# A two-layer attention kernel: own tiles per attention, a ring of eight projection matrices, bias added in 32x32 tiles, new orders

## What was changed

Each attention gets its own `QT`, `QR`, `KM`, `KR`, `V`, `NM` and `MT`, and SA and CA their own `YT`. The projection matrices lie in a ring of eight slots, and SyncE loads each of the sixteen (256 KB) again in every batch. `PR` has four half slots in place of six. The bias step `mb` runs sixteen matmuls of 32x32 tiles in place of four of 128x128; the bias tables are stored with their rows rotated by groups of 32 for that. `NM` is bf16, and its turn `mt` is a bf16 matmul with the identity in place of a float32 transpose. The lists of all engines are in a new order, with other lags.

```diff
-N_GP, N_PAIR, N_SLOT = 4, 2, 6
+N_GP, N_PAIR, N_SLOT, N_RING = 4, 2, 4, 8
...
+def row_group(h):
+    return 2 * (h // 8) + h % 4 // 2
...
 PE_ORDER = """
-    v.SA/2 yt.ff/3 mb.SA.0/2 mx.SA.0/2 q.XA/1 k.XA/1 mb.SA.1/2 mx.SA.1/2 pv.ENC.0/1 f1.B.1/3 mb.SA.2/2 mx.SA.2/2
...
+    mx.SA.2/2 et.ff/2 pv.CA.1/3 f1.A.1/2 mb.SA.0/2 mx.SA.0/2 f1.A.0/2 o.CA.0/3 mt.SA/2 o.CA.1/3 st.SA.0/2 f2.A/2
...
 SP_ORDER = """
-    ldX/1 store/3 ldC/0 ldXT/0 ldCT/0
+    ldC/1 w.k.SA/1 ldX/1 w.o.ENC/1 w.q.SA/1 w.q.XA/0 w.v.SA/1 w.k.XA/0 w.o.CA/2 store/3 ldXT/0 ldCT/0 w.v.XA/0
+    w.k.CA/1 w.o.SA/1 w.k.ENC/0 w.q.ENC/0 w.o.XA/0 w.q.CA/1 w.v.ENC/0 w.v.CA/1
 """
...
-        w_sb = sb("w_sb", [P, 16, KC, D])
+        w_ring = sb("w_ring", [P, N_RING, KC, D])
...
-        QT = {c: sb("QT" + c, [P, KC, LQ]) for c in "AB"}
+        QT = {a: sb("QT_" + PRE[a], [P, KC, queries(a)]) for a in range(4)}
...
-        NM = {c: sb("NM" + c, [P, TQ, P]) for c in "AB"}
+        NM = {a: sb("NM_" + PRE[a], [P, query_tiles(a), P], BF16) for a in range(4)}
...
+                    if kind == "w":
+                        slot = matrix_slot(*s[1:])
+                        free = matrix_free(s, it)
...
+                        wait(sp, free)
+                        settle(sp)
+                        sp.dma_start(w_ring[:, slot].rearrange("p c n -> p (c n)"), wm[:, 4 * s[2] + "qkvo".index(s[1])]).then_inc(
+                            matrix_in[slot]["sem"][SP_LAG[s]], 16)
+                        continue
...
+                        settle(pe)
+                        for v in range(4):
+                            for g in range(4):
+                                r, q0, nq = 32 * ((v + g) % 4), 32 * v, min(32, nt - 32 * v)
...
-                            mm(o, identb[0:nt, 0:nt], bias, start=True, stop=False)
+                                mm(o, identb[r:r + nq, r:r + nq], bias, start=True, stop=False, tile_position=(r, q0))
...
-                        i = project(b_, w_sb[:, 4 * a], src_q, queries(a))
+                             matrix_ready(kind, a, seq), free)
+                        i = project(b_, matrix("q", a), src_q, queries(a))
...
-                            i = tr(b_[:, P * t:P * t + nt], NM[ch][0:nt, t, :], ident[0:nt, 0:nt])
+                            i = mm(b_[:, P * t:P * t + nt], NM[a][0:nt, t, :], identb[0:nt, 0:nt], start=True, stop=True)
```

More of the change, by code:

```diff
@@ L87 @@
-    o.CA.0/2 o.CA.1/2 yt.SA/1 mx.ENC.0/0 q.SA/1 mt.ENC/0 k.SA/1 st.ENC.0/0
+    mx.SA.2/2 et.ff/2 pv.CA.1/3 f1.A.1/2 mb.SA.0/2 mx.SA.0/2 f1.A.0/2 o.CA.0/3 mt.SA/2 o.CA.1/3 st.SA.0/2 f2.A/2
+    yt.ff/3 st.SA.1/2 v.XA/1 f1.B.0/3 mx.XA.0/1 mem/2 f1.B.1/3 mx.XA.1/1 k.CA/2 pv.SA.0/2 st.SA.2/2 f1.B.3/3
+    f1.B.2/3 mt.XA/1 pv.SA.1/2 st.XA.0/1 et.ENC/1 o.SA.0/2 o.SA.1/2 st.XA.1/1 pv.XA.0/1 k.ENC/1 q.ENC/1 yt.CA/2
+    pv.XA.1/1 mb.ENC.0/1 mx.ENC.0/1 o.XA.0/1 q.CA/2 o.XA.1/1 mt.ENC/1 v.ENC/1 st.ENC.0/1 f2.B.1/3 mb.CA.1/2
@@ L88 @@
+    mx.CA.1/2 f2.B.0/3 mb.CA.0/2 mx.CA.0/2 yt.SA/1 pv.ENC.0/1 v.CA/2 mt.CA/2 k.SA/1 st.CA.1/2 o.ENC/1 q.SA/1
+    st.CA.0/2 q.XA/0 k.XA/0 mb.SA.1/1 mx.SA.1/1 pv.CA.0/2 v.SA/1 mb.SA.2/1
 """
 ACT_ORDER = """
-    st.ENC.0.1/1 qr.SA/2 v.SA/2 st.ENC.0.0/1 yt.ff/3 k.XA/1 q.XA/1 f1.B.1/3 mt.SA/2 f1.B.3/3 f1.B.2/3 f1.B.0/3
-    st.SA.2.0/2 st.SA.2.1/2 st.SA.0.1/2 qr.XA/1 st.SA.1.1/2 st.SA.0.0/2 v.XA/1 st.SA.1.0/2 et.ff/1 k.CA/2
-    f1.A.0/1 mt.XA/1 v.CA/2 st.XA.0.1/1 st.XA.0.0/1 f1.A.1/1 yt.CA/2 st.XA.1.0/1 st.XA.1.1/1 q.CA/2 qr.CA/2
@@ L93 @@
-    mem/1 mt.CA/2 st.CA.0.0/2 st.CA.0.1/2 et.ENC/0 st.CA.1.1/2 st.CA.1.0/2 k.ENC/0 q.ENC/0 qr.ENC/0 yt.SA/1
-    v.ENC/0 mt.ENC/0 q.SA/1 k.SA/1
+    et.ff/2 f1.A.1/2 mt.SA/2 f1.A.0/2 yt.ff/3 st.SA.0.0/2 v.XA/1 st.SA.1.0/2 st.SA.0.1/2 f1.B.0/3 mem/2
+    st.SA.1.1/2 k.CA/2 f1.B.1/3 st.SA.2.1/2 st.SA.2.0/2 mt.XA/1 f1.B.2/3 f1.B.3/3 st.XA.0.0/1 st.XA.0.1/1
+    et.ENC/1 st.XA.1.0/1 st.XA.1.1/1 k.ENC/1 q.ENC/1 qr.ENC/1 yt.CA/2 q.CA/2 qr.CA/2 mt.ENC/1 v.ENC/1
+    st.ENC.0.1/1 st.ENC.0.0/1 yt.SA/1 v.CA/2 mt.CA/2 k.SA/1 q.SA/1 qr.SA/1 st.CA.1.0/2 st.CA.0.1/2 st.CA.0.0/2
@@ L95 @@
+    st.CA.1.1/2 q.XA/0 k.XA/0 qr.XA/0 v.SA/1
 """
 DVE_ORDER = """
[L97 to L100, removed]
@@ L101 @@
-    ln.E1/0 ln.L0/1 st.CA.0.0/2 st.CA.0.1/2 nx.L0/1 nx.E1/0 st.CA.1.1/2 st.CA.1.0/2 pv.CA.0/2 ln.D1/1 pv.CA.1/2
-    nx.D1/1 kr.ENC/0 o.CA/2 mx.ENC.0.1/0 mx.ENC.0.0/0 ln.D3/2 nx.D3/2
+    mx.SA.2.0/2 mx.SA.2.1/2 pv.CA.1/3 mx.SA.0.1/2 mx.SA.0.0/2 o.CA/3 ln.D3/3 st.SA.0.0/2 nx.D3/3 st.SA.0.1/2
+    f2.A/2 kr.XA/1 st.SA.1.0/2 st.SA.1.1/2 mx.XA.0.0/1 mx.XA.0.1/1 mx.XA.1.0/1 mx.XA.1.1/1 ln.E1/1 st.SA.2.1/2
+    st.SA.2.0/2 kr.CA/2 pv.SA.0/2 nx.E1/1 pv.SA.1/2 o.SA/2 ln.D2/2 nx.D2/2 pv.XA.0/1 kr.ENC/1 pv.XA.1/1
@@ L103 @@
+    mx.ENC.0.0/1 mx.ENC.0.1/1 o.XA/1 ln.L0/1 st.ENC.0.1/1 nx.L0/1 st.ENC.0.0/1 f2.B.1/3 ln.D1/1 mx.CA.1.0/2
+    mx.CA.1.1/2 nx.D1/1 f2.B.0/3 mx.CA.0.0/2 mx.CA.0.1/2 pv.ENC.0/1 st.CA.1.0/2 st.CA.1.1/2 o.ENC/1 kr.SA/1
+    ln.E2/1 st.CA.0.1/2 st.CA.0.0/2 nx.E2/1 mx.SA.1.0/1 mx.SA.1.1/1 pv.CA.0/2
 """
 POOL_ORDER = """
-    ln.E2/1 add.dec_ff2/3 add.sa_bo/2 add.xa_bo/1 ln.D2/2 add.enc_ff2/1 ln.E1/0 ln.L0/1 add.ca_bo/2 affine/1
-    add.enc_bo/0 ln.D1/1 ln.D3/2
+    ln.D3/3 add.dec_ff2/3 ln.E1/1 add.sa_bo/2 add.xa_bo/1 ln.D2/2 ln.L0/1 add.enc_bo/1 affine/1 ln.D1/1 ln.E2/1
@@ L107 @@
+    add.enc_ff2/1 add.ca_bo/2
 """
 SP_ORDER = """
-    ldX/1 store/3 ldC/0 ldXT/0 ldCT/0
+    ldC/1 w.k.SA/1 ldX/1 w.o.ENC/1 w.q.SA/1 w.q.XA/0 w.v.SA/1 w.k.XA/0 w.o.CA/2 store/3 ldXT/0 ldCT/0 w.v.XA/0
+    w.k.CA/1 w.o.SA/1 w.k.ENC/0 w.q.ENC/0 w.o.XA/0 w.q.CA/1 w.v.ENC/0 w.v.CA/1
 """
@@ L145, with matrix_slot @@
 SC_AT = {s: i for i, s in enumerate(SC)}
+MATRICES = [("w", *s[0:2]) for s in PE if s[0] in ("q", "k", "v", "o") and (len(s) == 2 or s[2] == 0)]
+MATRIX_AT = {s: i for i, s in enumerate(MATRICES)}
+assert len(MATRICES) % N_RING == 0
+def matrix_slot(kind, a):
+    return MATRIX_AT["w", kind, a] % N_RING
 def first_writer(pair):
@@ L230 @@
         ordered(PE, PE_LAG, ("mt", a), s, 1)
[L231 to L235, removed]
 for s in F1A:
@@ L245 @@
 ordered(PE, PE_LAG, ("v", CA), ("mem",), 1)
-ordered(PE, PE_LAG, o_steps(CA)[-1], ("yt", SA), 1)
-ordered(PE, PE_LAG, o_steps(SA)[-1], ("yt", CA))
+for a in (SA, CA):
+    ordered(PE, PE_LAG, o_steps(a)[-1], ("yt", a), 1)
 ordered(PE, PE_LAG, o_steps(ENC)[-1], ("et", "ff"))
@@ L289, in build @@
         YF = sb("YF", [P, TQ, D])
-        YT = sb("YT", [P, KC, LQ])
+        YT = {a: sb("YT_" + PRE[a], [P, KC, LQ]) for a in (SA, CA)}
         YTF = sb("YTF", [P, KC, LQ])
         XN = sb("XN", [P, TQ, D])
-        QT = {c: sb("QT" + c, [P, KC, LQ]) for c in "AB"}
[L297 to L300, removed]
-        NM = {c: sb("NM" + c, [P, TQ, P]) for c in "AB"}
-        MT = {c: sb("MT" + c, [P, LQ], BF16) for c in "AB"}
+        QT = {a: sb("QT_" + PRE[a], [P, KC, queries(a)]) for a in range(4)}
+        QR = {a: sb("QR_" + PRE[a], [P, KC, queries(a)], BF16) for a in range(4)}
+        KM = {a: sb("KM_" + PRE[a], [P, KC, 2, keys(a)]) for a in range(4)}
+        KR = {a: sb("KR_" + PRE[a], [P, KC, 2, keys(a)], BF16) for a in range(4)}
+        V = {a: sb("V_" + PRE[a], [P, keys(a) // key_tile(a), H, HD + 1]) for a in range(4)}
+        NM = {a: sb("NM_" + PRE[a], [P, query_tiles(a), P], BF16) for a in range(4)}
+        MT = {a: sb("MT_" + PRE[a], [P, queries(a)], BF16) for a in range(4)}
         HIDB = sb("HID", [P, FC, LQ])
@@ L357, in build @@
         beta_done = signal("beta_done", POOL_LAG, of(POOL, "affine"))
-        loaded = {s[0]: signal(s[0] + "_landed", SP_LAG, [s], 16) for s in SP}
+        loaded = {s[0]: signal(s[0] + "_landed", SP_LAG, [s], 16) for s in SP if s[0] != "w"}
+        matrix_in = [signal(f"matrix_landed{slot}_", SP_LAG, [s for s in SP if s[0] == "w" and matrix_slot(*s[1:]) == slot], 16)
+                     for slot in range(N_RING)]
         w_loaded, built, lines_out, toep = sem("w_loaded"), sem("built"), sem("lines_out"), sem("toep")
@@ L365, in build @@
         flip_full, flip_out, zeroed = sem("flip_full"), sem("flip_out"), sem("zeroed")
-        settled = {nc.vector: sem("dve_settled"), nc.gpsimd: sem("pool_settled"), nc.sync: sem("sp_settled")}
+        settled = {nc.vector: sem("dve_settled"), nc.gpsimd: sem("pool_settled"), nc.sync: sem("sp_settled"),
+                   nc.tensor: sem("pe_settled")}
         block = stack.enter_context(nc.Block())
@@ L385, in wait @@
                     due[key] = sig["sem"][lag], value, it * sig["n"][lag]
-            for s, value, base in due.values():
+            for n_due, (s, value, base) in enumerate(due.values()):
+                if n_due and eng is nc.sync:
+                    settle(eng)
                 eng.wait_ge(s, base + value)
@@ L426, in pair_free, with matrix_users, matrix_free, matrix @@
             return (mx_done if x[0] == "mx" else p_ready if x[1] == XA else st_biased), x, seq
+        def matrix_users(x):
+            return o_steps(x[2]) if x[1] == "o" else [x[1:]]
+        def matrix_free(x, it):
```

(111 more changed lines are left out.)

31 lines of the change are left out of this document (13 added, 18 removed).

## The computation

```python
# layer 0: cross attention XA (x attends to ctx), residual, layer norm with gamma and beta
x = layernorm(x + mha(x, ctx)) * gamma + beta
# layer 1: an encoder over ctx, a decoder over x, with relative position biases
e = ctx + mha(ln1(ctx), ln1(ctx), bias=enc_rel)           # ENC
memory = e + relu(ln2(e) @ ff1 + b1) @ ff2 + b2           # width 1024 inside
y = x + mha(ln1(x), ln1(x), bias=dec_rel_self + causal)   # SA
y = y + mha(ln2(y), memory, bias=dec_rel_cross)           # CA
out = y + relu(ln3(y) @ ff1 + b1) @ ff2 + b2
```

## Baseline

| what | before |
|---|---|
| time, median of 3 runs | 5265.07 us (5264.01 to 5267.45) |
| the profiled execution, its own time | 5266.31 us |
| its span in the profile | 5264.1 us |
| mean granted TensorE clock | 0.976 of full |
| ScalarE busy | 49% of the span |
| GpSimd busy | 17% of the span |
| HBM traffic over the span | 16 GB/s |

### Profiler output for the unedited kernel

How to read it: one execution, slowest core, us unless ns; L and a number is a source line. 1 busy time by engine, 2 the same in 40 slices (tenths; PEclk the granted TensorE clock), 3 DMA queues, 4 the chain that set the end, 5 groups by cost and what they waited for, 6 DMA issues and landing times.

```text
span 5264.1 us, 121776 instructions
## 1 busy us (share of the span) xinstructions
PE 4869.5 (93%) x46626; PEld 3498.8 (66%) x46752; DVE 3716.8 (71%) x6262; ACT 2574.8 (49%) x5097; POOL 906.7 (17%) x1289
## 2 busy tenths in 40 slices
PE   5899999999999999999999999999999999999997
PEld 2567666666666666666676676666676666676674
DVE  1677777777777777777777777777777767777774
ACT  2455455545545545545545554554554554554452
POOL 0121121111111111112111111111211211211211
PEclk8899999999999999999999999999999999999998
DMA  4000000000000000000000000000000000000000
GB/s 159 11 17 12 12 16 12 12 16 12 12 16 12 12 14 13 12 13 15 12 13 11 16 12 12 16 12 12 16 12 12 16 12 12 16 12 12 16 12 5
DMA packets 91897, 86.73 MB, mean 16 GB/s; under 512 B 26128, under 2 KB 91344, under 8 KB 91344
## 3 DMA queue, kind: packets, MB, share of 16 engines
q1 hardware_dynamic: 91136, 76.68, 4.9%
q10 hardware_dynamic: 720, 9.47, 0.4%
HBM read 69.20 MB, written 16.92 MB: 16 GB/s over the span
## 4 chain that ended last, share of the span: by engine, by line
PE 72%; DVE 18%; issue 7%; ACT 1%; DMA 1%; DVEq 0%; SPq 0%; POOL 0%; ACTq 0%; POOLq 0%
PE GP L585 19%; PE GP L577 12%; PE GP L712 12%; PE SC L646 8%; PE SC L612 6%; PE GP L689 5%; PE SC L640 3%; DVE NMA L915 3%; DVE PR L924 3%; DVE OB L940 3%; PE SC L623 2%; PE GP L570 2%; DVE OB L945 2%; PE GP L702 1%; DVE YT L949 1%
## 5 line engine op out<-in xcount | busy, mean ns | idle before, releaser
L766 ACT ACTIVATE PR<-PR 128x1024 f32<-128x1024 f32 (+2 forms) x768 | 790.5, 1046 | 490.8 <-DVE PR L924 320.6
L915 DVE TENSOR_REDUCE NMB<-SC 128x4 f32<-128x1024 f32 (+2 forms) x640 | 734.3, 1188 | 329.8 <-PE SC L623 329.8
L585 PE MATMUL GP<-ff_sb,HID 128*128 128x256 f32 (+1 forms) x3072 | 713.7, 385 | 0.9 <-ACT HID L805 0.9
L585 PEld LDWEIGHTS GP<-ff_sb,HID 128*128 128x128 f32 (+1 forms) x3072 | 560.8, 187 | 118.5 <-issue 33.8
L924 DVE TENSOR_TENSOR PR<-SC,tk_sa 128x1024 f32<-128x1024 f32 x256 | 306.8, 1220 | 300.2 <-PE SC L646 300.2
L985 POOL TENSOR_SCALAR veE<-mvE 120x1 f32<-120x1 f32 x128 | 24.7, 193 | 2839.4 <-DVE mvE L886 2839.4
L805 ACT ACTIVATE HID<-GP,col_sb 128x256 f32<-128x256 f32 (+1 forms) x1024 | 351.4, 420 | 323.6 <-PE GP L712 323.6
L712 PE MATMUL GP<-YTF,ff_sb 128*128 128x256 f32 x2048 | 497.0, 391 | 1.1 <-ACT YTF L747 1.1
L940 DVE STREAM_TRANSPOSE OB<-GP 128x512 f32<-128x512 f32 x448 | 318.8, 712 | 230.6 <-PE GP L689 222.6
L712 PEld LDWEIGHTS GP<-YTF,ff_sb 128*128 128x128 f32 x2048 | 376.4, 191 | 94.4 <-issue 27.4
L915 DVE TENSOR_REDUCE NMA<-SC 128x8 f32<-128x960 f32 (+1 forms) x384 | 423.7, 1144 | 8.5 <-PE SC L623 7.0
(11 more groups left out here) (160 smaller groups left out, 8100.9 us busy)
## 6 DMA issues: line engine op xcount, KB each, us to landing
XT<-in_x_t SPq DMA_DIRECT2D x64, 256.0 KB, 2.8
X<-in_x SPq DMA_DIRECT2D x64, 256.0 KB, 2.7
out<-YF SPq DMA_DIRECT2D x64, 256.0 KB, 2.2
C<-in_ctxt SPq DMA_DIRECT2D x64, 120.0 KB, 2.1
CT<-in_ctxt_t SPq DMA_DIRECT2D x64, 120.0 KB, 2.5
w_sb<-in_wm ACTq DMA_DIRECT2D x1, 4096.0 KB, 13.8
ff_sb<-in_wff ACTq DMA_DIRECT2D x2, 2048.0 KB, 20.6
HID<-lines SPq DMA_DIRECT2D x4, 1024.0 KB, 5.2
```

The source lines that it names most:

```text
L585: i = mm(b_[0:nt, D * t:D * (t + 1)], src[:, k, nt * t:nt * (t + 1)], w[:, k, :], start=k == 0, stop=k == n_k - 1)
L766: nc.scalar.activation(dst, src, ACT.Exp).then_inc(p_ready["sem"][ACT_LAG[s]], 1)
L915: nc.vector.tensor_reduce(dst[:, :, 2 * cs[0]:2 * cs[0] + w], pair(s)[0:nt, :, 0:w * n].rearrange("p j (m n) -> p j m n", n=n), AX.X, ALU. ...
```

## Expected

TensorE, busy 4869.5 of 5264.1 us, was taken to bound the kernel. From 5265 us, 155 for the bias step, 10 for the bf16 turn and 50 for idle time were subtracted, giving 5050 us, range 4900 to 5220.

## Measured

Change in run time: -9.4%.

The changed kernel takes 4768.93 us (median, 4766.57 to 4769.89), against 5266.07 us of the kernel before in the same comparison: a ratio of 0.9056, 95% interval 0.904 to 0.9071. That is 497 us less, and outside the predicted range of 4900 to 5220.

What follows compares the result with a forecast made beforehand.

Steps and rivals of the forecast that it cites:

- the bound: Whole kernel: TensorE bounds it, busy 4869.5 of 5264.1 us and idle 395 us, with VectorE at 71%.
- shorter work of TensorE: TensorE's own steps: about 155 us less from the bias step and 10 us less from the bf16 turn.
- the term for idle time: TensorE's waits: 50 us off, as own tiles and a new order may dissolve a 126.4 us wait.
- the bias step: `mb`, six per batch in 64 batches: 0.55 us against 0.96 if all sixteen matmuls run together, about 155 us less.
- new waits: TensorE's idle time: four exponential slots for six and twenty loads per batch in SyncE's list bring waits; no separate size.
- the reloads: Projection matrices, 4 MB a batch: they share no engine with the chain; no time was added for them.
- the slower outcome: Bias step: only four row groups run together, 0.32 us more a step, 5378 us; chance of slower by over 0.2%: 0.13.
- The 10 us of it for the turn: Turn of the maxima, `mt`: bf16 in place of float32 was put at 10 us saved.

## Afterwards

### Why the prediction was wrong

The kernel ends 497 us earlier, not 215. The direction and the bound were right: TensorE was the busiest engine and is so still, at 97%. Of the 215 us, 165 were to come from shorter work of TensorE and 50 from less idle time. By the traces it was 188 us of shorter work, 236 of less idle time and 58 of the clock, with some 15 in the start and the end. So the term for idle time was mis-sized by far, and the clock was missing from the sum; the bias step, said to hold the largest saving, holds less than the waits.

**Main cause: the new order filled TensorE's waits.** With the old bias and turn of the maxima put back into the new kernel, and only the order, the own tiles, the ring and the four half slots kept, it took 4900.62 us: 362 of the 497 us. By the traces a batch at the full clock fell from 78.40 to 73.88 us in that run, and TensorE's idle time in it from 4.5 to 0.3 us. The largest single wait was that between the two score steps of the decoder's cross attention, 2.58 us in every batch, while VectorE added the bias to the first step's scores and so emptied its PSUM. The new order puts 2.78 us of other work there. Put back alone, by moving two steps of TensorE and three of VectorE in the new kernel, that gap cost 236 us. So for this wait the order is shown to be the cause; for the smaller ones, some 1.6 us a batch, no run parts the order from the own tiles.

**The step that failed: 50 us for the idle time.** The forecast saw the wait of a score step on VectorE's bias, 126.4 us in 49 batches, took 50 us off for all idle time, and set new waits against the rest, from the smaller set of exponential slots and from the reloads in SyncE's one list. The changed kernel has 236 us less idle time, 3.68 us a batch, and 241 us less over the whole run (395 to 154). Two things were missed. The 126.4 us are 49 of 64 batches, 165 us in all, and the other waits of TensorE in the same stretch added 78 us to them. And the new waits didn't come: those that the profile lists in the kernel after add up to 20 us between 1000 and 4400 us, and none of them is for a DMA or an exponential slot.

**The term that was missing: the clock.** In the kernel before the granted clock fell to half (1.2 GHz) behind the wait of 2.58 us, in two neighbouring batches out of every four or five; that is 0.91 us a batch on average, 58 us in all. In the kernel after there is no fall between 210 and 4660 us, and every batch takes 71.6 to 71.9 us. That the idle stretch is what the fall hangs on was shown with idle work, in the old order with the short steps: six matmuls that nobody reads, put into the gap, took the falls away and made the kernel about 115 us faster (5090.23 against 5205.09). The Trainium skill, "TensorE: Matmul & The Clock Gate", part 1, says that activity is what releases the throttle; the trace agrees, at 1.2 GHz behind the gap and at 2.4 GHz with the gap filled.

**The bias in small tiles: right in mechanism, too small in size.** The forecast had 0.55 us a step in place of 0.96 if all sixteen parts run together, added up from the starts, the streaming and one change of tile shape. The step takes 0.37 us, and the matmuls in front of it take some 0.09 longer than ahead of a whole-array step (1.97 against 1.88 us). So all sixteen do run together, and the slower outcome, in which only four row groups do and a step takes 1.28 us, did not happen. The Trainium skill, "TensorEngine Tiling (Array Packing)", key properties, says that changing the tiling mode drains TensorE; the 0.09 us agree with that. Bias and turn together were put at 165 us and brought about 132 in the new order: 2.58 us of busy time a batch, of which half a microsecond returned as waits; the other 0.3 us a batch of shorter work came with the order (73.91 to 73.59). The 10 us of it for the turn came from no row, and no run tried it alone.

**What the sum could not see: the terms are not additive.** The same two steps brought 58 us in the old order, where VectorE's wait grew from 2.58 to 2.88 us and the clock fell in every batch, and 132 in the new one.

**The reloads cost nothing that shows.** This part held: 25% of the DMA engines' time in place of 4%, and no wait of TensorE for it.

What stays open: whether a good order could be had with the shared tiles. The new list runs `k.SA` and `q.SA` of one batch ahead of the last `st.CA` of another, so it needs them apart; a move of three steps of TensorE into the gap within the old lists (5634.29 us) went wrong through ScalarE's order. Nor was the ring or the number of slots tried alone, and why a gap of 2.58 us brings the clock down in some batches and one of 2.88 in nearly all is not known.

### What to carry to other kernels

When the busiest engine stands at 93%, list its waits per loop pass and see what ends each one: their whole sum, here 4.2 us a pass, is the most that a new order can take from them, and it belongs in the range; this change took 3.7 of it. Add to each wait what the clock does behind it: here one wait of 2.58 us cost about 3.5 us a pass in the old kernel (2.58 and 0.91 for the clock) and 3.8 put back into the new one. A saving on the engine that waits may bring far less than its own size until the waits are filled: the same two steps brought 58 us in the one order and 132 in the other.

### What the runs showed of the hardware

A loop of TensorE that was 40 instructions longer (twenty matmuls and their weight loads, put into the old order with the short steps) stood still for 4 us at its first step in nearly every batch: the instruction queue moved 565 packets of about 16 KB in place of 33, nine in one pass of the loop, and the kernel took 5546.82 us in place of 5205.09. With twelve more instructions it moved 33 packets, and no such stretch came up. The Trainium skill, "Runtime: NRT & Kernel Launch", section "Instruction fetch mechanics", tells of 16 KiB blocks of 256 instructions and room for 2048 on TensorE. The packets' size agrees. The limit here lay lower than that room: by the records of a pass, a loop of some 1,710 instructions ran without new fetches and one of some 1,740 did not. Where the fetching sets in for other loops no run shows. So before TensorE gets many more and smaller matmuls, as with bias tiles of 32x32, the length of its loop is worth a look: with the small tiles alone (some 800 matmuls a batch) the queue moved 33 packets.

Sixteen 32x32 matmuls of 512 columns in bf16, each on its own part of the array, took 0.37 us to the next step, where one whole-array matmul of 512 columns took 0.24. And the kernel became faster by giving TensorE useless work: 2.84 us of matmuls in a gap of 2.88 us saved about 115 us in 64 batches.
